# Output bias of three attentions: from one GpSimd addition to one-row products on TensorE

**Profile.** The page is one execution under the profiler, slowest core; times in us unless marked ns, Lnnn a source line. Parts: engine busy times, 40 slices in busy tenths (PEclk is TensorE's granted clock), DMA queues, the critical chain, the costliest instruction groups (busy, mean ns, idle before and its releaser), DMA issues.

```text
span 2068.4 us, 29664 instructions
## 1 busy us (share of the span) xinstructions
PE 1644.5 (80%) x10535; PEld 1239.8 (60%) x10536; DVE 1113.6 (54%) x2157; ACT 839.5 (41%) x1848; POOL 267.3 (13%) x282
## 2 busy tenths in 40 slices
PE   4999961893888773588879999999677763899997
PEld 3677650673555441355545777878444433899997
DVE  5555437415799997656634355453666656222221
ACT  3555430222876642255555322221577740322221
POOL 1110000533111000211100000000100001233332
PEclk9999975897899885699999999999788975999999
DMA  7534251126542406655405000000655426422221
GB/s 152 69 57 53 32 206 65 39 34 131 73 72 39 55 1 229 110 73 73 62 2 226 1 1 1 1 0 1 113 72 71 62 70 220 153 36 36 37 38 26
DMA packets 87318, 144.28 MB, mean 70 GB/s; under 512 B 13802, under 2 KB 74738, under 8 KB 83826
## 3 DMA queue, kind: packets, MB, share of 16 engines
q1 hardware_dynamic: 69538, 109.15, 23.8%
q0 software_dynamic: 17664, 33.57, 10.3%
HBM read 75.63 MB, written 27.79 MB: 50 GB/s over the span
## 4 chain that ended last, share of the span: by engine, by line
PE 58%; DVE 25%; ACT 5%; issue 5%; DMA 4%; SPq 2%; DVEq 0%; POOL 0%; ACTq 0%; POOLq 0%
PE ps L1268 12%; PE ps L1373 7%; PE ps L1384 7%; PE ps L906 4%; PE ps L963 3%; DVE probs L2011 3%; DVE mx L1918 3%; PE ps L897 3%; PE ps L1255 3%; PE ps L1188 2%; PE ps L869 2%; PE ps L1178 2%; PE ps L814 2%; ACT pT L1506 2%; PE ps L832 1%
## 5 line engine op out<-in xcount | busy, mean ns | idle before, releaser
L1918 DVE TENSOR_REDUCE mx<-ps 128x2 f32<-128x512 f32 x256 | 169.9, 686 | 148.1 <-PE ps L872 76.8
L1501 ACT ACTIVATE pT<-ps 128x512 f32<-128x512 f32 x256 | 146.0, 595 | 165.6 <-PE ps L900 91.4
L897 PE MATMUL ps<-Qpack,Kpack 99*128 99x256 bf16 (+1 forms) x768 | 168.5, 293 | 34.4 <-ACT pT L1506 16.6
L869 PE MATMUL ps<-Kpack,Qpack 97*128 97x256 bf16 x512 | 118.9, 293 | 47.4 <-DVE mx L1918 27.2
L1373 PEld LDWEIGHTS ps<-xgT,XNT 128*128 128x128 f32 x1280 | 150.4, 193 | 2.0
L906 PE MATMUL ps<-pT,V 128*32 128x256 f32 x1536 | 114.4, 413 | 45.8 <-DVE V L1937 39.2
L1373 PE MATMUL ps<-xgT,XNT 128*128 128x128 f32 x1280 | 150.6, 276 | 0.0
L337 POOL DMA_DIRECT2D Kpack<-KP x144 | 76.3, 538 | 568.4 <-DVE KP L1880 369.3
L1384 PE MATMUL ps<-w,mid 128*128 x640 | 144.6, 379 | 0.0
L1506 ACT ACTIVATE pT<-ps,nmax 128x256 f32<-128x256 f32 x256 | 118.0, 495 | 57.2 <-DVE nmax L1928 56.2
L897 PEld LDWEIGHTS ps<-Qpack,Kpack 99*128 99x128 bf16 (+1 forms) x768 | 73.1, 103 | 100.9 <-ACT pT L1506 28.7
(11 more groups left out here) (302 smaller groups left out, 3296.8 us busy)
## 6 DMA issues: line engine op xcount, KB each, us to landing
Qpack<-QP SPq DMA_DIRECT2D x192, 128.0 KB, 6.9
Kpack<-KP POOLq DMA_DIRECT2D x144, 128.0 KB, 4.6
w<-in_w SPq DMA_DIRECT2D x16, 1024.0 KB, 6.7
ctxT<-in_ctxT SPq DMA_DIRECT2D x32, 256.0 KB, 7.2
h<-h_rows SPq DMA_DIRECT2D x2, 4096.0 KB, 21.9
wd<-in_wd SPq DMA_DIRECT2D x4, 1536.0 KB, 14.9
Kpack<-KP SPq DMA_DIRECT2D x48, 128.0 KB, 4.2
xn_rows<-xn SPq DMA_DIRECT2D x16, 256.0 KB, 2.9
```

Of the source, the lines that this page charges most:

```text
L869: mm = pe.matmul(A[2 + h % 2][:, t], Qpack[j][0:MASK_ROW + 1, h, t * P:(t + 1) * P], Kpack[j][0:MASK_ROW + 1, h], start=True, stop=L != 0)
L897: mm = pe.matmul(A[h % ring][:, t], Kpack[par][0:rows, h, t * P:(t + 1) * P], Qpack[par][0:rows, h], start=True, stop=L != 0)
L1501: act.activation(pT[h % 8][:], A[h % 2][:], ACT.Exp).then_inc(s["exp_done"], 1)
L1918: dve.tensor_reduce(mx[:, :, h], A[2 + h % 2][:], AX.X, ALU.max).then_inc(s["smax_done"], 1)
```

**Timings so far.**

| | before |
|---|---|
| time, median of 3 | 2070.23 us (2069.33 to 2074.56) |
| profiled execution | 2070.09 us, span 2068.4 us |
| TensorE (PE) busy | 1644.5 us, 80% of the span |
| VectorE (DVE) busy | 1113.6 us, 54% |
| ScalarE (ACT) busy | 839.5 us, 41% |
| GpSimd (POOL) busy | 267.3 us, 13% |
| chain that ended last | PE 58%, DVE 25%, ACT 5%, issue 5%, DMA 4% |

**Computes.**

```python
# L = 1, 2, 3; attention over 16 heads of 16, queries from layernorm(x), keys and values from ctx
out = out.transpose(0, 2, 1, 3).reshape(B, Sq, DIM)
return out @ wo.T + bo
...
x = x + jnp.tanh(g_xattn[L]) * attention(layernorm(x), ctx, ...)
```

**Modification.** The output product of attentions 1 to 3 starts each of its two tiles `t` with a product over one row: a row of 128 ones (one element repeated) as one operand, the bias row `bo` as the other. The `wo` products then add to it in PSUM, so the bias goes through the same gate and addition as the rest. The tile `bog`, its VectorE operation, GpSimd's addition to `X` and the waits on it are gone. `bias_ready` is raised once in an attention instead of twice.

```diff
-        bog = sb("bog", [P, D], F32, att)
...
-                if L != 0:
-                    pool.wait_ge(s["bias_ready"], 2 * i + 2)
-                    pool.wait_ge(s["xn_ready"], 8 * (ln_order["att", L] + 1))
-                    pool.tensor_tensor(X[:], X[:], bog[:].unsqueeze(1).to_broadcast([P, NT, D]), ALU.add)\
-                        .then_inc(s["bias_added"], 1)
...
-                    mm = pe.matmul(P1[:, t], lhs[:, c, t * P:(t + 1) * P], wo[:, c], start=c == 0, stop=c == tiles - 1)
+                    if L != 0 and c == 0:
+                        pe.matmul(P1[:, t], ones_f[0:1, 0:1].to_broadcast([1, P]), bo[0:1, :], start=True, stop=False)
+                    mm = pe.matmul(P1[:, t], lhs[:, c, t * P:(t + 1) * P], wo[:, c], start=L == 0 and c == 0, stop=c == tiles - 1)
...
-                        act.wait_ge(s["bias_ready"], 2 * i + 1)
+                        act.wait_ge(s["bias_ready"], i + 1)
...
-                    dve.tensor_scalar(bog[:], bo[:], tg[:, L:L + 1], None, ALU.mult).then_inc(s["bias_ready"], 1)
...
-                def bias_in():
-                    dve.wait_ge(s["bias_added"], sum(l != 0 for l in n_att[:i + 1]))
-
-                if L > 1:
-                    bias_in()
...
-                        if back == 0:
-                            bias_in()
                         residual(back)
```

More of the change, by code:

```diff
@@ L299, in program @@
         names = ("f2_staged x_load0 x_load1 ident_ready tg_ready gates_loaded ln_stats ln_std ln_mid xn_ready "
-                 "xnt_psum xnt_done w_loaded qk_loaded bias_ready bias_added ctx0 ctx1 ctx2 ctx3 q_psum k_psum v_psum q_evac k_evac q_r1 "
+                 "xnt_psum xnt_done w_loaded qk_loaded bias_ready ctx0 ctx1 ctx2 ctx3 q_psum k_psum v_psum q_evac k_evac q_r1 "
                  "k_r1 q_mid k_mid q_split k_split pack0 pack1 pack2 pack_k0 pack_k1 pack_k2 v_copied v_ready smax_ps smax_done mT_ps m_hi m_lo mrow "
```

**Outcome.** The kernel now needs 1.7% more time.

| | before | with the change |
|---|---|---|
| time, median | 2069.78 us (2068.78 to 2074.56, 4 runs) | 2105.44 us (2101.37 to 2114.75, 4 runs) |
| ratio to before | 1 | 1.0170 (95% interval 1.0146 to 1.0194) |
| span of the profiled execution | 2068.4 us | 2099.8 us |
| TensorE busy | 1644.5 us | 1686.4 us |
| VectorE busy | 1113.6 us | 1097.2 us |

The kernel became 1.7% slower, about 36 us, where 18 us were forecast with a range that ended at 25 us more than before.

A forecast was written before the change was run, and what follows sets the result against it. TensorE's output product was taken to bound attentions 2 and 3, VectorE mostly attention 1. Added products summed to 20 us, less 2 us hidden in idle time, almost nothing credited for removed additions: 2088 us, range 2078 to 2095.

The forecast's parts named there:

- The removal of GpSimd's additions is worth almost nothing: Start of attentions 1 to 3: removing three GpSimd additions gains almost nothing, since first scores ended a 9.56 us transfer wait.
- the opposite case: Start of attentions 1 and 3: VectorE stalls (8.5, 6.7 us) count, half the products hide: 2065 us; faster 3%.
- The output product is on the chain in every batch of attentions 2 and 3: Attentions 2 and 3: TensorE's output product lies on the chain of waits in every batch, so added products cost time.
- A bias product costs what its neighbours cost: Output product, attentions 1 to 3: one row still streams 256 columns; two in attention 2 cost 0.96 us, last batch 1.9.
- Added streaming is 20 us, of which 2 us hide: Attentions 1 to 3: 48 one-row products add 20 us; 2 us come off for additions that slip into idle time.
- The terms of attentions 1 and 2: Attention 1: 1.4 us plus about 1.5 us; attention 2: 0.96 us in seven batches, 1.9 us in the last, 8.6 us.
- In attention 1 only the last batch and one other pay: Attention 1, where VectorE carries the chain: bias products cost 1.4 us in the last batch, about 1.5 us in another.

**Why the forecast of slower was right and its size wrong.**

The main cause of the measured 36 us is that TensorE loses time at each change between the bias product over one row and the products over 96 or 128 rows around it. With the bias products made over 128 rows (identity times the bias, which lies in all partitions) the kernel took 2082.59 us (2081.65 to 2086.26) instead of 2105.44 us (2101.37 to 2114.75): 23 us go with these changes. The trace shows the price of one: at the full clock the bias product took 0.62 us, and 0.43 us where it had 128 rows like the product ahead of it; the two output products behind it took 1.06 us, and 0.86 us there. That is 0.19 to 0.20 us for each change, and 0.30 us at the lower clock (1.15 and 2.00 us against 0.85 and 1.71 us).

Counted in the order of TensorE's instructions there are 18, 25 and 31 more such changes in attentions 1, 2 and 3 than before. That is two, three and four in most batches: in attentions 1 and 2 many bias products follow products that fill only 32 columns of the array, and a change stood there already. An estimate from these rows: 74 changes cost 14 us at 0.19 us and 22 us at 0.30 us, if all of them are on the chain. So the changes account for most of the 23 us; the rest may be the granted clock, which was 0.881 to 0.890 with one row and 0.891 to 0.894 with 128. At equal clock the effect is clean: a middle batch of attention 2 at a granted clock of 1.00, which is full, took 27.53 us with one row and 26.96 us with 128 rows, a difference of three changes.

The Trainium skill says this as a rule: on the page "TensorEngine Tiling (Array Packing)", section "Key Properties", "Changing tiling mode (not just tile) drains the TensorE". The trace agrees with it: at a change the next weight load started together with its product instead of 0.21 us ahead of it, and 0.19 to 0.20 us were lost at the full clock, each way. The section "Available Configurations" of that page lists divisions of 32, 64 and 128 rows. The runs agree: a bias product over 64 rows cost as much as one over a single row (2101.1 us), and one over 96 rows as little as one over 128 (2085.24 us), one execution each.

Point by point:

- *The removal of GpSimd's additions is worth almost nothing.* Right. Without the additions and without any bias product the kernel took 2074.41 us, 1.0014 of before with an interval from 0.9998 to 1.0031. The addition had held a VectorE subtraction for 9.14 us, which took 0.69 us without it, but TensorE waited for packed queries 9.56 us before, and 9.56 us without the additions; in attention 3 it waited 10.39 us before and 10.60 us without them. So the opposite case, in which the stalls at the start of attentions 1 and 3 come back as time, did not arise.
- *The output product is on the chain in every batch of attentions 2 and 3.* Right: the chain has it in all eight batches of both, before and after.
- *A bias product costs what its neighbours cost, since one row and 128 rows stream the same 256 columns.* This step failed. The forecast put the changes at nothing: it priced the product by itself and not with its neighbours, and a change cost 0.19 us on entry and 0.19 us on exit. With the changes set aside the price held, 0.43 us. The kernel before had shown a change: in attention 2 the four output products behind products that fill 32 columns took 1.92 us, and in attention 3 two behind products over 96 rows took 0.87 us. 1.92 less twice 0.87 leaves 0.18 us, which is one change. The forecast used both numbers without asking why they differ.
- *Added streaming is 20 us, of which 2 us hide.* Too high. The same 48 products over 128 rows took 8.2 us more than the kernel without products and 12 us more than the kernel before. From the first to the last addition to `X` they cost 2.2, 2.6 and 9.4 us in attentions 1, 2 and 3 against the kernel without products, and 0.6, 5.8 and 9.6 us against before, where 2.9, 8.6 and 9 us were summed. The terms of attentions 1 and 2 were too large. In attention 2, a middle batch at a granted clock of 0.94 took 28.03 us with two products over 128 rows and 27.32 us before: 0.7 us, where 0.96 us was summed, which held half of a change that stands there anyway. Other such batches ran at 1.00 and took 26.96 us, less than before. What raised the clock there is not shown.
- *In attention 1 only the last batch and one other pay.* Wrong about the batches. Before, the chain has the output product in these two; with bias products it has it in five, with one row and with 128 rows alike. The stretch from the first to the last addition to `X` in attention 1 grew by 7.9 us with one row and by 0.6 us with 128 rows. The granted clock was 0.88 in the first and 0.91 in the second and before, so how much of the 7.9 us is changes and how much clock stays open.

So slower was forecast from a term that exists but is smaller, and the largest term was missing. That 18 us is half of what was measured is in part luck: the two errors offset each other. 18 us were forecast, and 36 us were measured: about 23 us with the changes, 8 us of products, and 4 us between the kernel without products and the one before, which lie within the uncertainty.

**What to carry to other kernels.**

Before a small product is slipped between large ones, look at how many rows and columns each of them uses: where the forms in the trace go between 1 or 64 rows and 96 or 128, or between 32 and 128 columns, count 0.2 us for each change at the full clock, as measured here, on top of the streaming. Count only the changes that are new: in attention 1, 14 of 32 replaced one that was there. A bias that lies in all 128 partitions can be added with the identity as the other operand, over all 128 rows, with no change of its own; here that was 23 us cheaper than one row. And a stalled engine is worth its stall only if the next engine waits for it: 8.45 us of stall vanished here, and the wait for the packed queries behind it stayed at 9.5 us.

**What was not expected of the hardware.**

- TensorE pays 0.19 to 0.20 us, at the full clock, between products over 1 or 64 rows and products over 128 rows, and nothing measurable between 96 and 128 rows (0.43 and 0.86 us for the product and its followers). The next weight load, 0.19 us long, then starts with its product and not 0.21 us ahead of it.
- A VectorE subtraction of two SBUF operands took 9.14 us instead of 0.69 us while GpSimd added in SBUF for 8.82 us. The Trainium skill, page "SBUF — State Buffer", section "Who interferes with whom", says that a VectorE instruction with two SBUF inputs contends with a GpSimd instruction that reads SBUF; the trace agrees, with 8.45 us for one subtraction.
- The granted clock differs from trace to trace and from batch to batch, and the time with it, by several us. The kernel before took 2065.95 us at a mean of 0.896 and 2076.31 us at 0.887. In the middle batches of attention 2 it was 0.94 in both kernels without bias products, 0.94 or 1.00 with products over 128 rows, and 1.00 with products over one row; the cause is not shown.
